# Second shared FFN: the table of expert slots summed by one-hot matmuls in PSUM in place of GpSimd scatters

## The chip, the core and the metric

The program runs on one core of a Trainium2 chip, as one launch. The metric is device time in microseconds (us) of one execution; less is better. Times given below are the median of several runs, or belong to the one execution that the hardware profiler recorded, which has a time of its own.

## The reference, cut to what matters

The network is attention, a dense-routed FFN, a second attention and a second FFN, over 4096 tokens of 512 channels. The change lies in the second FFN. It has 64 experts in 8 sets of 8; each token takes 6 of them, and each expert takes at most CAP = 96 tokens:

```python
scores = sigmoid(x @ gate_w)                       # [tokens, 64]
# best 4 of 8 sets (by their two best biased scores), then the best 6 experts in those
topk_w = 2.5 * scores[topk] / sum(scores[topk])
order = argsort(flat_e)                            # by expert, tokens in order
pos = arange - searchsorted(se, se)                # place of the token in its expert's list
slot = where(pos < CAP, pos, CAP)                  # CAP = 2 * (512 * 6 // 64) = 96
buf[expert, slot] = x[token]
h = silu(buf @ w_gate) * (buf @ w_up);  out = h @ w_down
routed[token] = sum over its experts of weight * out[expert, slot]
shared = (silu(x @ ws_gate) * (x @ ws_up)) @ ws_down
```

Each layer takes the layer-normalised rows and adds its result to the unnormalised ones.

## The kernel before, in words

The program is six stages, one after the other, each a block in which every engine runs its own list of instructions and waits on semaphores; a stage begins when all engines and all their DMAs of the last one are done. The stage of the change is `second_ffn_shared` (tiles named e_...), followed by `second_ffn_experts` (f_...).

**Work of the shared stage.** 32 tiles of 128 tokens are taken as 8 groups (GROUPS) of 4 tiles (GROUP). For a group g, x is loaded into `xt` (four groups fit), normalised by ScalarE into `xn` (`normalise`), stored to the DRAM rows `xs`, transposed by TensorE through `pj` and split into a high and a low float32r part by ScalarE and VectorE (`take_x`). `route` multiplies it by the gate weights (12 matmuls of 128x128x512), `route_back` turns the logits, `scores` takes the sigmoid, `choose` (VectorE, some 40 small instructions) finds the chosen experts and the weights, `counts` sums on TensorE how many earlier tokens chose each expert, and `place_slots` (VectorE) makes from that the slot number of each token and choice. `project` (3 times 12 matmuls), `silu`, `hidden`, `hidden_high`/`hidden_low`, and `output` (4 times 6 matmuls) are the shared FFN itself; `add_output` adds it to x and SP stores the rows.

**The table.** Which token stands in which of the 64 x 96 slots is a DRAM table of 6144 integers. It is first filled with padding ids (`empty`); then, for each group, GpSimd scatters 128 token ids at a time with an indirect DMA, once for each of the 4 tiles and 6 choices (`scatter`, lines 2120 to 2131), 192 DMAs in all. The expert stage reads the table, turns it, and gathers rows by it.

**The order of work** is written out by hand in each engine's loop over bodies g = 0 to 7. TensorE (lines 2228 to 2245): project(g) m = 0, 1, 2; transposes(g+2) for c = 0, 1; counts(g+1); transposes(g+2) for c = 2, 3; route(g+2); output(g,0), (g,1); route_back(g+2); output(g,2), (g,3). From body 6 on there is no group g+2, and only projects, counts and outputs are left. ScalarE (2320 to 2331): silu and hidden_high of both halves of g, take_x(g+2), take_logits(g+2), scores(g+2), root(g+3), normalise(g+3). VectorE (2509 to 2523): choose(g+1), hidden and hidden_low of g, take_x(g+2), place_slots(g+1), add_output(g,0..3), statistics(g+3). SP (2085 to 2098): store of the weights of g+1, loads of expert g into slot g of the weight rings, store of the out rows of g, store of `xn` of g+3, load of x of g+4. Ahead of the loops stand groups 0 and 1 (up to scores), place_slots(0) and the splits of the shared weights; project(0) waits for these splits.

**The rings** `wg_ring`, `wu_ring`, `wd_ring` have 8 slots of one expert each, 384 KB each a slot and ring. The shared weights first lie in slot 7. The expert stage needs one expert after another, from slot 0 on, and loads the next ones from ScalarE's queue.

## Time and profile before

| | us |
|---|---|
| median of 3 runs (2738.8 to 2746.65) | 2743.8 |
| the profiled execution, its own time | 2737.68 |
| its span | 2735.9 |
| TensorE busy in the span | 2378.3 (87%) |
| VectorE busy | 1368.9 (50%) |
| GpSimd busy | 1015.9 (37%) |
| ScalarE busy | 805.9 (29%) |
| shared stage of the second FFN, first and last DMA issue | 1997.88 and 2299.22 |
| expert stage, first DMA issue | 2312.28 |

Spans of matmuls overlap, since they are pipelined, and the end of a matmul is modelled. PE is TensorE, PEld its weight loads, DVE VectorE, ACT ScalarE, POOL GpSimd; SPq is the issue of a DMA by SyncE. PEclk is the clock granted to TensorE, as a share of full speed; its two levels are 1.2 GHz (0.5) and 2.4 GHz (1.0).

### The profile page before, as it was taken

What the parts mean: (1) busy time and instruction counts of PE and PEld (TensorE: products, weight loads), DVE (VectorE), ACT (ScalarE), POOL (GpSimd) and SP (SyncE); (2) the same over time, 40 slices, a digit from 0 to 9 for tenths busy, and PEclk for the clock granted to TensorE, in tenths of its full rate; (3) what the DMA queues carried; (4) which work ended last, traced back from release to release, by engine and by line L of the source; (5) the groups of instructions that cost most, each with busy time, mean ns of one, the idle gap of its engine ahead of it and who ended that gap; (6) DMA issues with size and microseconds to landing.
All of it is one profiled execution on the core that took longest, in us unless ns stands there. A gap on an engine that the chain in (4) does not pass through costs nothing. (4 is left out here: it accounts for less than half of the span.)

```text
span 2735.9 us, 37062 instructions
## 1 busy us (share of the span) xinstructions
PE 2378.3 (87%) x11745; PEld 1591.5 (58%) x11746; DVE 1368.9 (50%) x2585; ACT 805.9 (29%) x1530; POOL 1015.9 (37%) x1311
## 2 busy tenths in 40 slices
PE   6999999997799995999999689898648876888886
PEld 4566666664577774444444556666436553666664
DVE  5666666655543432222223397887946662222222
ACT  4545454552332321111112223232133330111110
POOL 1211212111112122455555354654317775444443
PEclk9999999998899998999999899999868886999998
DMA  3000000000555444555555201100034432899995
GB/s 108 1 32 31 31 31 15 15 16 32 151 109 79 115 63 126 115 89 89 91 90 83 65 31 47 38 31 31 16 132 116 131 116 84 221 252 247 252 258 113
DMA packets 137781, 252.77 MB, mean 92 GB/s; under 512 B 34464, under 2 KB 44064, under 8 KB 137696
## 3 DMA queue, kind: packets, MB, share of 16 engines
q1 hardware_dynamic: 79712, 120.94, 16.3%
q0 software_dynamic: 35584, 64.69, 12.9%
q10 hardware_dynamic: 22400, 66.07, 8.0%
q8 instruction: 46, 0.75, 0.1%
q14 instruction: 39, 0.32, 0.0%
HBM read 167.66 MB, written 83.98 MB: 92 GB/s over the span
## 5 line engine op out<-in xcount | busy, mean ns | idle before, releaser
L1314 PE MATMUL c_up<-w,c_xgT 128*128 x576 | 273.7, 598 | 1.6 <-ACT c_xgT L1341 1.6
L414 ACT ACTIVATE a_w<-a_sc,a_shift 128x256 f32<-128x256 f32 (+3 forms) x512 | 229.1, 534 | 147.3 <-PE a_sc L327 143.7
L257 POOL TENSOR_TENSOR a_carrier<-a_shift 128x1 f32<-128x1 f32 x128 | 42.1, 329 | 520.9 <-ACT a_w L414 520.9
L2129 POOL DMA_INDIRECT table<-e_token_now,e_slot_now x192 | 190.3, 991 | 58.7 <-issue 58.7
L1665 PE MATMUL d_qkv_p<-wq_h,d_xnT_h 128*128 128x512 f32 x368 | 162.2, 441 | 15.8 <-POOL d_xnT_l L1607 15.8
L1314 PEld LDWEIGHTS c_up<-w,c_xgT 128*128 128x128 f32 x576 | 104.6, 192 | 107.4 <-issue 107.4
L1687 PE MATMUL d_op<-d_wo,d_aoT 128*128 128x512 f32 x256 | 123.4, 627 | 30.8 <-ACT d_aoT L1755 30.8
L1666 PE MATMUL d_qkv_p<-wq_l,d_xnT_h 128*128 128x512 f32 x368 | 148.4, 403 | 0.0
L1667 PE MATMUL d_qkv_p<-wq_h,d_xnT_l 128*128 128x512 f32 x368 | 148.4, 403 | 0.0
L1299 PE MATMUL c_yp<-w,c_hT 128*128 x288 | 137.1, 599 | 5.3 <-DMA w<-in_w_down_dram 4.2
L1237 POOL TENSOR_TENSOR c_carrier<-ident 128x1 f32<-128x1 f32 x144 | 69.3, 481 | 191.8 <-DMA x<-c_y,c_ids 94.8
L2649 PE MATMUL f_yp<-wd_ring,f_hT 96*96 96x512 f32 x256 | 139.4, 672 | 0.9 <-DVE f_hT L2725 0.9
L2733 DVE TENSOR_SCALAR f_y<-f_yp,f_xg 96x512 f32<-96x512 f32 x64 | 47.8, 747 | 165.8 <-PE f_yp L2649 139.6
L1348 ACT ACTIVATE c_sil<-c_up 128x256 f32<-128x256 f32 x72 | 27.6, 384 | 345.8 <-PE c_up L1314 345.8
L1254 POOL DMA_INDIRECT x<-c_y,c_ids x72 | 115.0, 1598 | 34.7 <-issue 30.2
L270 PE MATMUL a_pj<-a_xh,a_w_h 128*128 128x512 f32 x256 | 108.7, 424 | 14.0 <-issue 12.4
L2662 PEld LDWEIGHTS f_up<-wg_ring,f_xgT 128*96 128x96 f32 x512 | 91.4, 179 | 44.5 <-issue 42.4
L814 POOL TENSOR_TENSOR b_carrier<-b_eps 128x1 f32<-128x1 f32 x8 | 1.5, 192 | 286.6 <-DVE b_slot_now L1040 286.6
L530 DVE RECIPROCAL a_sums<-a_sums 128x512 f32<-128x512 f32 x32 | 107.1, 3346 | 0.0
L1367 DVE TENSOR_SCALAR c_y<-c_yp,c_ids 128x512 f32<-128x512 f32 x72 | 54.0, 751 | 105.5 <-PE c_yp L1299 86.5
L1384 DVE TENSOR_TENSOR c_h<-c_sil,c_up 128x256 f32<-128x256 f32 x72 | 30.3, 421 | 150.7 <-ACT c_sil L1348 150.7
L2604 POOL DMA_INDIRECT out_dram<-f_y,f_ids x64 | 93.1, 1454 | 33.0 <-issue 14.3
(340 smaller groups left out, 5896.3 us busy)
## 6 DMA issues: line engine op xcount, KB each, us to landing
wg_ring<-in_w_gate_dram ACTq DMA_DIRECT2D x56, 384.0 KB, 4.0
wu_ring<-in_w_up_dram ACTq DMA_DIRECT2D x56, 384.0 KB, 5.3
wd_ring<-in_w_down_dram ACTq DMA_DIRECT2D x56, 384.0 KB, 6.7
x<-a_xt SPq DMA_DIRECT2D x8, 1024.0 KB, 4.3
b_xt<-x SPq DMA_DIRECT2D x8, 1024.0 KB, 5.6
rows<-b_xn SPq DMA_DIRECT2D x8, 1024.0 KB, 5.5
x<-b_xt SPq DMA_DIRECT2D x8, 1024.0 KB, 12.4
d_xt<-x SPq DMA_DIRECT2D x32, 256.0 KB, 2.8
```

Source lines behind the costliest of these rows:

```text
L270: pe.matmul(out, lh, rh, start=start, stop=False)
L414: nc.scalar.activation(w[:, s % W_RING, r, P * kc:SEQ], sc[:, r, P * kc:SEQ], ACT.Relu, bias=shift[:], scale=ATTN_SCALE).then_inc(sc_taken, 1)
L530: dve.reciprocal(sums[:], sums[:]).then_inc(inverse_ready, 1)
L1254: nc.gpsimd.indirect_dma_start(x2, bass.IndirectOffsetOnAxis(ap=ids[:, r, 0:1], axis=0), y[:, r % 2, :], None, compute_op=ALU.add).then_in ...
L1299: ins = pe.matmul(yp[:, p, :], hT[:, p, P * f:P * (f + 1)], w2[:, bass.ds(e * HC1 + f, 1), :].rearrange("p a c -> p (a c)"), start=(f == 0 ...
L1314: ins = pe.matmul(up[:, p, :], xgT[:, p, P * c:P * (c + 1)], w13[:, bass.ds(e * CC + c, 1), :].rearrange("p a f -> p (a f)"), start=(c == ...
L1665: pe.matmul(out, high, wq_h[:, c, cols], start=(c == 0), stop=False)
L1666: pe.matmul(out, high, wq_l[:, c, cols], start=False, stop=False)
L1667: ins = pe.matmul(out, low, wq_h[:, c, cols], start=False, stop=(c == CC - 1))
L1687: ins = pe.matmul(op[:, l % 2, :], aoT[:, l % 2, P * c:P * (c + 1)], w_o[:, c, :], start=(c == 0), stop=(c == CC - 1))
L2129: nc.gpsimd.indirect_dma_start(table, bass.IndirectOffsetOnAxis(ap=slot_now[:, at, i, k:k + 1], axis=0), token_now[:, at, i:i + 1], None, ...
L2649: ins = pe.matmul(yp[:, r % 2, :], hT[:, r % 2, CAP * f:CAP * (f + 1)], wd_ring[:, r % RING, f, :], start=(f == 0), stop=(f == 1))
```

## The change

The slot number s = 96 e + place is no longer computed. place = 8 a + b is split into its high part a (12 values) and low part b (8 values). For each half group (2 tiles) GpSimd writes, with 12 compares, one-hot rows over (a, e) for each of the 8 experts of a set (`in_a`), and ScalarE writes, with 8 Squares and then 2 Relus (`tokens_in`), rows over (b, e) that hold token + 1 where b is the place's low part and 0 elsewhere (`in_b`). TensorE sums in_a^T in_b over the tokens into a PSUM bank that stays for the whole stage, 8 matmuls of 128x96x64 a tile (`table_slots`), 256 in all. At the end VectorE keeps the entries of equal expert (`own_rows`) and SP stores the table with one DMA. The expert stage reads it in pieces of 8 entries, in another order, and puts padding ids where it is 0. The scatters and the first fill of the table are gone. `xn` now lies in slots 4 to 6 of `wu_ring`, so that the loads of experts 4 to 7 move from SP's bodies 4 to 7 to body 6; `lg` lies in the PSUM bank of `lgT`, and route waits for the scores of the group before. In TensorE's order table_slots(g,0) comes behind project(g), table_slots(g,1) ahead of output(g,0). In ScalarE's order tokens_in(g,1) comes ahead of take_logits, tokens_in(g+1,0) behind normalise, ahead of silu(g+1,0).

```diff
@@ -1896,7 +1896,12 @@
...
-NO_SLOT = 1.0e6
+LOW = 8
+HIGH = CAP // LOW
+CHOSEN = 8192.0
+ROUND = 1.5 * 2.0 ** 26
 RING = 8
...
@@ -1913,6 +1918,9 @@
         H2B = H2 - P
         TOP_SENT = 8 - TOP2
+        XN_AT = RING - 4
+        HALVES = 2
+        PAIR = GROUP // HALVES
         SET_SENT = 8 - TOP_SETS
@@ -1927,15 +1935,16 @@
...
-        empty = sb("e_empty", [E2, CAP], U32)
-        region = sb("e_region", [P, E2])
-        token_id = sb("e_token_id", [P, TILES])
+        token_up, token_down = (sb(f"e_token_{n}", [P, TILES]) for n in ("up", "down"))
+        low_bias = sb("e_low_bias", [P, LOW])
...
-        xn = sb("e_xn", [P, GROUP, C])
+        xn = wu_ring[:, XN_AT:RING - 1, :, :].rearrange("p r c f -> p (r c f)")[:, 0:GROUP * C]\
+            .rearrange("p (i c) -> p i c", i=GROUP)
...
@@ -1959,17 +1968,26 @@
...
-        fits = sb("e_fits", [P, GROUP, E2])
-        slot_top = sb("e_slot_top", [P, GROUP, 8])
-        slot_none = sb("e_slot_none", [P, GROUP, 8])
-        slot_now = sb("e_slot_now", [P, 2, GROUP, 8], U32)
-        token_now = sb("e_token_now", [P, 2, GROUP], U32)
+        rounded = weight
+        place_a = sb("e_place_a", [P, GROUP, E2])
+        place_b = sb("e_place_b", [P, GROUP, E2])
+        in_a = sb("e_in_a", [P, PAIR, SETS, HIGH, PER_SET], F32R)
+        in_b = sb("e_in_b", [P, PAIR, SETS, LOW, PER_SET], F32R)
+        own = sb("e_own", [CAP, PER_SET])
+        owned = sil[0:CAP, 0, :].rearrange("q (k b e) -> q k b e", k=SETS, b=LOW)
+        rows_of = sb("e_rows_of", [CAP, SETS, LOW])
...
-        lg = ps("e_lg", [P, GROUP, P])
+        lg = lgT[:].rearrange("p (i e) -> p i e", i=GROUP)
...
+        slots = ps("e_slots", [CAP, SETS, LOW, PER_SET])
...
@@ -2069,7 +2090,6 @@
...
             sp.wait_ge(set_up, SET_UP)
-            sp.dma_start(table.rearrange("(e s) one -> e (s one)", e=E2), empty[:]).then_inc(rows_set, 16)
...
@@ -2085,9 +2105,19 @@
             for g in range(GROUPS):
                 if g + 1 < GROUPS:
                     store_weights(g + 1)
-                if g == RING - 1:
+                if g < XN_AT:
+                    load_expert(g)
+                elif g == LAST - 1:
+                    sp.wait_ge(xn_stored, 16 * GROUPS)
+                    sp.wait_ge(pj_full, turn_use(LAST, CC - 1) + 1)
                     sp.wait_ge(w_split, 5)
-                load_expert(g)
+                    for e in range(XN_AT, RING):
+                        load_expert(e)
+                if g == LAST:
+                    sp.wait_ge(rows_ready, 1)
+                    sp.dma_start(table.rearrange("(a e k b) one -> (a e) (k b one)", a=HIGH, e=PER_SET, k=SETS),
+                                 rows_of[:].rearrange("q k b -> q (k b)")).then_inc(rows_stored, 16)
                 for i in (GROUP - 2, GROUP - 1):
                     sp.wait_ge(pj_taken[i % 2], out_use(g, i) // 2 + 1)
                 sp.dma_start(group_rows(out[0:TOKENS, :], g), group_tiles(g)).then_inc(x_stored, 16)
@@ -2111,33 +2142,21 @@
...
-            iota(empty[:], [[1, CAP]], TOKENS, 0)
-            iota(region[:], [[CAP, E2]], 1, 0)
-            iota(token_id[:], [[P, TILES]], 0, 1)
-            nc.gpsimd.memset(carrier[:], 0.0).then_inc(set_up, 1)
...
-            def scatter(g, at):
-                pool.wait_ge(slots_ready, g + 1)
-                pool.wait_ge(carried, g)
-                nc.gpsimd.tensor_tensor(carrier[:, 0:1], eps[:], eps[:], ALU.add).then_inc(carried, 1)
-                for i in range(GROUP):
-                    for k in range(TOP2):
-                        nc.gpsimd.indirect_dma_start(
-                            table, bass.IndirectOffsetOnAxis(ap=slot_now[:, at, i, k:k + 1], axis=0),
-                            token_now[:, at, i:i + 1], None, bounds_check=SLOTS2 - 1, oob_is_err=False)\
-                            .then_inc(scattered[at], 16)
-            scatter(0, 0)
-            scatter(1, 1)
-            with pool.Fori(1, GROUPS // 2) as n:
-                scatter(2 * n, 0)
-                scatter(2 * n + 1, 1)
-            for at in range(2):
-                pool.wait_ge(scattered[at], GROUPS // 2 * SCATTERS)
+            iota(token_up[:], [[P, TILES]], 1, 1)
+            iota(token_down[:], [[-P, TILES]], -1, -1)
+            for b in range(LOW):
+                nc.gpsimd.memset(low_bias[:, b:b + 1], (LOW - 1) / 2 - b).then_inc(set_up, 1)
+            for g in range(GROUPS):
+                pool.wait_ge(place_ready, g + 1)
+                for half in range(HALVES):
+                    n = g * HALVES + half
+                    if n > 0:
+                        pool.wait_ge(slots_full, n)
+                    places = place_a[:, PAIR * half:PAIR * (half + 1), :].rearrange("p i (e k) -> p i k e", k=SETS)
+                    for a in range(HIGH):
+                        ins = nc.gpsimd.tensor_scalar(in_a[:, :, :, a, :], places, LOW * a - CHOSEN, None, ALU.is_equal)
+                    ins.then_inc(a_ready, 1)
...
@@ -2163,7 +2182,7 @@
                 for c in (CC - 2, CC - 1):
                     pe.wait_ge(pj_taken[c % 2], turn_use(g, c) // 2 + 1)
                 if g > 0:
-                    pe.wait_ge(lgT_taken, g)
+                    pe.wait_ge(score_ready, g)
...
@@ -2171,8 +2190,6 @@
             def route_back(g):
                 pe.wait_ge(lgT_taken, g + 1)
-                if g > 0:
-                    pe.wait_ge(score_ready, g)
...
@@ -2190,6 +2207,18 @@
...
                 ins.then_inc(cnt_full, 1)
+            def table_slots(g, half):
+                pe.wait_ge(a_ready, g * HALVES + half + 1)
+                pe.wait_ge(b_ready, g * HALVES + half + 1)
+                for i in range(PAIR):
+                    t = half * PAIR + i
+                    for k in range(SETS):
+                        ins = pe.matmul(slots[:, k, :, :], in_a[:, i, k, :, :], in_b[:, i, k, :, :],
+                                        start=(g == 0 and t == 0 and k == 0), stop=(g == LAST and t == GROUP - 1),
+                                        skip_group_check=True)
+                ins.then_inc(slots_full, 1)
             def project(g, m):
@@ -2228,6 +2257,7 @@
             for g in range(GROUPS):
                 for m in range(3):
                     project(g, m)
+                table_slots(g, 0)
                 if g + 2 < GROUPS:
                     transposes(g + 2, 0)
                     transposes(g + 2, 1)
@@ -2237,6 +2267,7 @@
                     transposes(g + 2, 2)
                     transposes(g + 2, 3)
                     route(g + 2)
+                table_slots(g, 1)
                 output(g, 0)
                 output(g, 1)
                 if g + 2 < GROUPS:
@@ -2273,6 +2304,23 @@
...
+            def tokens_in(g, half):
+                n = g * HALVES + half
+                act.wait_ge(place_ready, g + 1)
+                if n > 0:
+                    act.wait_ge(slots_full, n)
+                places = place_b[:, PAIR * half:PAIR * (half + 1), :].rearrange("p i (e k) -> p i k e", k=SETS)
+                for b in range(LOW):
+                    ins = nc.scalar.activation(in_b[:, :, :, b, :], places, ACT.Square, bias=low_bias[:, b:b + 1])
+                ins.then_inc(b_steps, 1)
+                act.wait_ge(b_steps, n + 1)
+                for i in range(PAIR):
+                    t = slice(GROUP * g + half * PAIR + i, GROUP * g + half * PAIR + i + 1)
+                    ins = nc.scalar.activation(in_b[:, i, :, :, :], in_b[:, i, :, :, :].bitcast(F32), ACT.Relu,
+                                               bias=token_up[:, t], scale=token_down[:, t])
+                ins.then_inc(b_ready, 1)
...
@@ -2317,6 +2365,7 @@
             normalise(2)
             act.wait_ge(w_split, 5)
+            tokens_in(0, 0)
             for g in range(GROUPS):
                 for f in range(2):
                     silu(g, f)
@@ -2324,11 +2373,15 @@
                 if g + 2 < GROUPS:
                     for c in range(CC):
                         take_x(g + 2, c)
+                tokens_in(g, 1)
+                if g + 2 < GROUPS:
                     take_logits(g + 2)
                     scores(g + 2)
                 if g + 3 < GROUPS:
                     root(g + 3)
                     normalise(g + 3)
+                if g + 1 < GROUPS:
+                    tokens_in(g + 1, 0)
...
@@ -2445,38 +2498,38 @@
             def place_slots(g):
                 dve.wait_ge(cnt_full, g + 1)
+                middle = -(LOW - 1) / 2
...
                     steps.wait()
...
                                                  ALU.add))
                     steps.wait()
...
-                steps.mark(dve.scalar_tensor_tensor(out=fits[:], in0=place[:], scalar=float(CAP), in1=chosen[:],
-                                                    op0=ALU.is_lt, op1=ALU.mult))
-                steps.wait()
-                steps.mark(dve.tensor_tensor(place[:], place[:], region[:].unsqueeze(1).broadcast_to(G3), ALU.add))
-                steps.wait()
-                steps.mark(dve.tensor_tensor(place[:], place[:], fits[:], ALU.mult))
-                steps.wait()
-                carry(10)
-                for i in range(GROUP):
-                    ins = dve.max(slot_top[:, i, :], place[:, i, :])
-                steps.mark(ins)
-                steps.wait()
-                steps.mark(dve.tensor_scalar(slot_none[:], slot_top[:], 0.0, NO_SLOT, ALU.is_equal, ALU.mult))
-                steps.wait()
-                steps.mark(dve.scalar_tensor_tensor(out=slot_top[:], in0=slot_top[:], scalar=1.0, in1=slot_none[:],
-                                                    op0=ALU.subtract, op1=ALU.add))
-                steps.wait()
-                if g > 1:
-                    dve.wait_ge(scattered[g % 2], g // 2 * SCATTERS)
-                dve.tensor_scalar(token_now[:, g % 2, :], token_id[:, GROUP * g:GROUP * (g + 1)], 0.0, None, ALU.add)
-                dve.tensor_copy(slot_now[:, g % 2, :, :], slot_top[:]).then_inc(slots_ready, 1)
+                steps.mark(dve.scalar_tensor_tensor(out=place[:], in0=chosen[:], scalar=-CHOSEN, in1=place[:], op0=ALU.mult,
+                                                    op1=ALU.add))
+                steps.wait()
+                steps.mark(dve.tensor_scalar(rounded[:], place[:], ROUND, None, ALU.add))
+                steps.wait()
+                if g > 0:
+                    dve.wait_ge(a_ready, HALVES * g)
+                    dve.wait_ge(b_ready, HALVES * g)
+                steps.mark(dve.tensor_scalar(place_a[:], rounded[:], ROUND, None, ALU.subtract))
+                steps.wait()
+                dve.tensor_tensor(place_b[:], place[:], place_a[:], ALU.subtract).then_inc(place_ready, 1)
+            def own_rows():
+                dve.wait_ge(slots_full, HALVES * GROUPS)
+                steps.mark(dve.tensor_tensor(owned[:], slots[:], own[:].unsqueeze(1).unsqueeze(1)
+                                             .broadcast_to([CAP, SETS, LOW, PER_SET]), ALU.mult))
+                steps.wait()
+                dve.tensor_reduce(rows_of[:], owned[:], AX.X, ALU.add).then_inc(rows_ready, 1)
...
@@ -2517,6 +2571,8 @@
                         take_x(g + 2, c)
                 if g + 1 < GROUPS:
                     place_slots(g + 1)
+                else:
+                    own_rows()
                 for i in range(GROUP):
                     add_output(g, i)
                 if g + 3 < GROUPS:
@@ -2581,7 +2640,8 @@
...
-            sp.dma_start(ids_rows[:], table.rearrange("(e s) one -> e (s one)", e=E2)).then_inc(ids_loaded, 16)
+            sp.dma_start(ids_rows[:].rearrange("x (a b) -> x a b", a=HIGH),
+                         table.rearrange("(a x b) one -> x a (b one)", a=HIGH, b=LOW)).then_inc(ids_loaded, 16)
...
@@ -2747,10 +2809,15 @@
                     pick_ids(e + AHEAD + 1, (r + AHEAD + 1) % ROWS_RING, which == "first" and r < ROWS_RING - AHEAD - 1)
             dve.wait_ge(ids_loaded, 16)
-            dve.tensor_copy(ids_rows_f[:], ids_rows[:]).then_inc(ids_float, 1)
+            dve.wait_ge(padding_set, 1)
+            dve.scalar_tensor_tensor(out=ids_rows_f[:], in0=ids_rows[:], scalar=0.0, in1=padding[:], op0=ALU.is_equal,
+                                     op1=ALU.mult).then_inc(ids_steps, 1)
+            dve.wait_ge(ids_steps, 1)
+            dve.scalar_tensor_tensor(out=ids_rows_f[:], in0=ids_rows[:], scalar=1.0, in1=ids_rows_f[:], op0=ALU.subtract,
+                                     op1=ALU.add).then_inc(ids_float, 1)
...
-            dve.wait_ge(ids_steps, 1)
+            dve.wait_ge(ids_steps, 2)
             for e in range(AHEAD + 1):
                 pick_ids(e, e, True)
             turns(dve, expert)
```

## Rows read from the trace of the kernel before

**Rows 1.** Busy time in one stretch: start:end, us, busy and count per engine, PEclk, DMA

```profile
2183.00:2215.00 32.00, 24.88 (x108) 18.49 (x107) 21.48 (x84) 12.71 (x18) 22.36 (x25) 0.89 0.43 140
```

**Rows 2.** The page, costliest groups: the scatters

```profile
L2129 POOL DMA_INDIRECT table<-e_token_now,e_slot_now x192 | 190.3, 991 | 58.7 <-issue 58.7
```

**Rows 3.** Timeline of the stage's end: start us, us, engine, line, operation

```profile
2299.22 0.40 SPq L2093 DMA_DIRECT2D out_dram<-e_xt  x1
2299.94 0.97 POOL L2129 DMA_INDIRECT table<-e_token_now,e_slot_now  x1 [0.32 <-issue]
2312.28 0.47 SPq L2584 DMA_DIRECT2D f_ids_rows<-table  x1
```

**Rows 4.** DMA issues of the whole run: KB each, median us to landing

```profile
out_dram<-e_xt SPq DMA_DIRECT2D x8, 1024.0 KB, 4.4
...
f_ids_rows<-table SPq DMA_DIRECT2D x1, 24.0 KB, 2.1
b_wroute<-in_route_dram SPq DMA_DIRECT2D x1, 18.0 KB, 3.1
```

**Rows 5.** Timeline of VectorE: place_slots(0), the splits behind it, hidden(4,0)

```profile
2042.62 0.42 DVE L2449 TENSOR_SCALAR e_place<-e_cnt 128x256 f32<-128x256 f32 x1 [2.27 <-PE e_cnt L2189]
...
2046.03 1.02 DVE L2486 TENSOR_TENSOR e_wu_l<-wg_ring,e_wu_h 128x512 fp32r<-128x512 f32 x2
...
2194.61 0.68 DVE L2368 TENSOR_TENSOR e_sil<-e_sil,e_up 128x512 f32<-128x512 f32 x1
```

**Rows 6.** Groups of ScalarE by shape: busy us, mean ns, idle before

```profile
L2259 ACT ACTIVATE e_xn<-e_xt,e_offset,e_rstd 128x512 f32<-128x512 f32 x32 | 23.5, 804 | 3.5 <-DVE e_offset L2353 3.5
...
L2251 ACT ACTIVATE e_std<-e_mean_var,e_eps 128x4 f32<-128x4 f32 x8 | 2.4, 298 | 30.3 <-DVE e_mean_var L70 30.3
...
L1747 ACT ACTIVATE d_e<-d_s 128x128 f32<-128x128 f32 x4 | 1.2, 310 | 47.6 <-DVE d_s L1816 47.6
```

**Rows 7.** Timeline of ScalarE, body 4: normalise(7), silu(4,0), take_logits(6)

```profile
2186.58 2.93 ACT L2259 ACTIVATE e_xn<-e_xt,e_offset,e_rstd 128x512 f32<-128x512 f32 x4 [0.44 <-DVE e_offset L2353]
...
2190.82 0.60 ACT L2284 ACTIVATE e_sil<-e_up 128x512 f32<-128x512 f32 x1
...
2207.36 0.59 ACT L2269 COPY e_wroute<-e_lgT 128x512 f32<-128x512 f32 x1 [5.23 <-PE e_lgT L2147]
```

**Rows 8.** Timeline of TensorE: two of counts(7)'s 64-column matmuls, two passes each

```profile
2257.81 0.33 PE L2187 MATMUL e_cnt<-e_chosen,ones 128*128 128x64 f32 x2
2257.98 0.39 PE L2189 MATMUL e_cnt<-e_chosen,ones 128*128 128x64 f32 x2
```

**Rows 9.** Timeline of TensorE, body 4: transposes(6,0) and (6,2), output(4,0)

```profile
2190.52 1.03 PE L2158 MATMUL e_pj<-ident,e_xn 128*128 128x128 f32 x8
...
2199.53 1.97 PE L2158 MATMUL e_pj<-ident,e_xn 128*128 128x128 f32 x8 [4.07 <-DVE e_xnT_l L2359]
...
2207.16 0.39 PE L2145 MATMUL e_pj<-e_wd_h,e_hT_h 128*128 128x512 f32 x1
```

**Rows 10.** Busy time of TensorE and its granted clock: route(6), then body 6's outputs

```profile
2202.90:2207.10 4.20, 4.15 (x12) 0.64 0.02 4
2260.80:2273.40 12.60, 12.57 (x24) 0.50 0.14 41
```

**Rows 11.** Timeline, bodies 6 and 7: hidden_high(g,1), then the first output matmul

```profile
2259.39 0.61 ACT L2292 CAST e_hT_h<-e_sil 64x512 fp32r<-64x512 f32 x1 [0.87 <-DVE e_sil L2368]
...
2260.83 0.79 PE L2145 MATMUL e_pj<-e_wd_h,e_hT_h 128*128 128x512 f32 x1 [2.46 <-DVE e_hT_l L2373]
...
2285.25 0.61 ACT L2292 CAST e_hT_h<-e_sil 64x512 fp32r<-64x512 f32 x1 [0.76 <-DVE e_sil L2368]
...
2286.64 0.50 PE L2145 MATMUL e_pj<-e_wd_h,e_hT_h 128*128 128x512 f32 x1 [2.77 <-DVE e_hT_l L2373]
```

**Rows 12.** Groups of GpSimd by shape

```profile
L1623 POOL TENSOR_TENSOR d_q<-d_part 128x512 f32<-128x512 f32 x24 | 57.5, 2397 | 40.7 <-DVE d_part L1849 39.4
...
L58 POOL TENSOR_SCALAR_AFFINE_SELECT ones<-ones 128x128 f32<-128x128 f32 x1 | 0.3, 293 | 0.0
```

35 lines of the change are left out of this document (21 added, 14 removed).

## The prediction, written before the changed kernel was run

> **What bounds the kernel now.** I read the spans first, then busy time by stage, then the timelines of the stage that the diff touches. The whole span is 2735.9 us (2737.68 us with what lies around it). The diff touches the stage of the second shared FFN, from 1997.9 to 2312.3 us, and a little of the first microseconds of the expert stage behind it. In the full groups of that stage no engine is full: in 32 us TensorE works 25, VectorE 21.5, GpSimd 22 and ScalarE 13 [rows 1]. So the bound is a chain, and the timelines give it. TensorE: route(g+2), four outputs; then VectorE: last add_output, statistics(g+3), choose(g+1 of the next body), hidden, take_x; then route again. One turn takes some 33 us. TensorE's projects, first transposes and counts, and all of ScalarE's and GpSimd's work, lie beside it. GpSimd's 192 scatters cost 0.99 us each and 0.30 us of issue between them [rows 2], 31 us a group, but nobody in the loop waits for them; only the end of the stage does. The last out store is issued at 2299.22 and lands after some 4.4 us [rows 3, 4], so at about 2303.7; the last scatter is issued at 2299.94 and ends at 2300.9, yet the expert stage's first DMA goes out only at 2312.28 [rows 3]. That is 8.6 us in which only the last scatters drain.
>
> **What the change removes.** (a) The drain: with the scatters gone the stage ends with its out store. Gain 8.6 us. The table store replaces it, but is issued ahead of the last out store. (b) place_slots(0) stands in front of the weight splits that project(0) waits for; it runs from 2042.62 to 2046.03, 3.4 us [rows 5]. The new one is six instructions of the same shapes, without the four maxima and five short steps: some 2.2 us. Gain 1.2 us. In later groups place_slots lies in VectorE's wait for the outputs, so nothing more. (c) The 31 us of GpSimd a group: nothing, as nobody waited.
>
> **What it adds to ScalarE.** tokens_in is eight Squares of 128 elements and two Relus of 512, twice a group. An activation with pointer operands costs 0.804 us at 512 elements and 0.298 us at 4 [rows 6], so 0.42 us at 128; four in a row took 2.93 us [rows 7], 0.09 us less each than their durations. So 7 x 0.33 + 0.42, 0.2 us for b_steps, and 0.71 + 0.80: 4.4 us a half. Bounds: an Exp of 128 elements took 0.310 us [rows 6], which gives 3.5 us; no overlap at all gives 5.2 us. I take 4.4, as these ops have pointer operands too.
> The half tokens_in(g,1) is free in bodies 0 to 5: ScalarE idles 5.2 us before take_logits [rows 7]. That cover would be gone if a half took over 5.2 us. take_logits is queued behind it, and TensorE's route_back behind that, two outputs later. place_slots(g+1) now waits for its b_ready too, with add_output behind it: at 2208 and 0.8 us of its last two ops, ahead of the first output's end.
> The half tokens_in(g,0) stands between normalise and silu, where the cover is thinner. silu(4,0) ended at 2191.42 [rows 7] and hidden(4,0) began at 2194.61 [rows 5], when VectorE had finished choose: 3.2 us. 4.4 - 3.2 = 1.2 us late, on the chain; everything of the group follows. Five bodies (1 to 5) at 1.2 and body 0 at 0.9: 6.9 us. Body 6 has no normalise ahead of it: nothing. Each Square or Relu could need another table load; Copy and Identity need none here. The Trainium skill (ScalarE: Activation LUTs, Table sets: the hidden batching unit) has relu, copy and identity as fillers of every set. [...]
>
> **What it adds to TensorE.** 16 matmuls of 64 columns a half. Nearest row: counts' 64-column matmuls, two passes from 2257.81 to 2257.98 [rows 8], 0.085 us each at the full clock, and so 0.17 at half clock. 16 make 1.35 or 2.7 us. Bounds 1.0 us (columns and weights alone at 0.06 each) and 2.7.
> - table_slots(g,1) stands between route and output(g,0), on the chain. At output(4,0) the clock had just become full: its first matmul starts at 2207.16 [rows 9], behind a route at a mean of 0.64 [rows 10]. So 1.35 us in six bodies: 8.1 us.
> - table_slots(g,0) waits for b_ready, which comes 4.4 us after normalise: at 2193.9 against the end of project at 2190.52 [rows 9]. TensorE waits 3.4 us (clock down), then 2.7 us of slots, 2.0 of transposes, 3.4 of counts (8 matmuls in two passes each, 0.34 at half clock for 64 columns and more for the wider): 2202.0. The transposes behind it began at 2199.53 [rows 9], 2200.7 with ScalarE's delay. So 1.3 us more at worst, 0 at the full clock; I take 1.0 in bodies 1 to 5: 5 us. In body 0 project ends later against normalise: nothing.
> - Body 6 has no route, so no cover. hidden_high(6,1) ends at 2260.0 and the first output began at 2260.83 [rows 11]. Now tokens_in(6,1) comes first, to 2264.4, then 16 matmuls at half clock to 2267.1: 6.3 us.
> - Body 7 likewise: hidden_high(7,1) ends at 2285.86, output began at 2286.64 [rows 11]; now 2285.9 + 4.4 + 2.7 = 2293.0, and the first matmuls lose the full clock: 6.6 us.
>
> **GpSimd** does 12 compares of 128 elements a half. A contiguous affine select of 128x128 took 0.293 us [rows 12]: 3.5 us a half; twice that for strides is 7. Before body 7's second half it starts when table_slots(7,0) is done, at about 2285, and ends at 2288.5 to 2292, beside ScalarE's 2290.3. Nothing. VectorE's own_rows (two ops of 512, 1.4 us) runs while output(7,0) is made, and SP's last store, queued behind rows_ready, needs all four outputs anyway: nothing.
>
> **DMAs.** The loads of experts 4 to 7 wait for body 6 and go out there, 12 issues of some 0.5 us and 4.6 MB, at about 2257 to 2280; the expert stage, which starts at 2312 [rows 3], needs expert 4 only after four others. SP's body-6 store behind them has no waiter. Nothing. The table is read back in 768 pieces of 32 bytes where 64 were: a read of 512 pieces landed after 3.1 us, this one now after 2.1 [rows 4]; with one more VectorE op, 1.5 us (bounds 0.5 and 2.5).
>
> **Sum.** 6.9 + 8.1 + 5 + 6.3 + 6.6 - 1.2 - 8.6 + 1.5 = 24.6 us on the profiled execution, 2737.7 to 2762.3. That execution is 6.1 us under the median of the runs, 2743.8; on the median 2768. The low ends (tokens_in 3.5, slots 1.0, no queue behind them, read 0.5) give 0.3 x 6 + 6 x 1.0 + 3.7 + 3.7 - 1.2 - 8.6 + 0.5 = 5.9: 2750. The high ends (5.2; 2.7; 1.3) give 12 + 16.2 + 6.5 + 7.1 + 7.4 - 1.2 - 8.6 + 2.5 = 42: 2786.
>
> **Rivals.**
> 1. Faster: the new matmuls keep TensorE's clock up. The mechanism sits at the start of route and of the last two bodies' outputs. Route ran at a mean of 0.64 of full speed, body 6's outputs for 12.6 us at 0.50 [rows 10], although TensorE never paused in them. At full speed route's 12 matmuls take 2.8 us in place of some 4.8 (6 bodies: 12 us), the two last output stretches some 7.2 us (half of 12.6, and the starts) in place of 12.6 and 11.8 (10 us). Body 6's and 7's slots give back 2.7, the queue behind table_slots(g,0) 5, project(7) 1.8 and the second transposes 0.9 each, 5.4: another 15. 24.6 - 37 = -12: 2731. It decides where the granted clock at route's first matmul is 1.0. For: more matmuls in the gaps. Against: they are small, and now there is a wait of 3.4 us ahead of them, longer than the 2.5 us behind which body 6's outputs began at half speed. 0.12.
> 2. Hidden after all: tokens_in fits its 3.2 us and the slots are at their low end: 2746 to 2751, no change that shows. 0.13.
> 3. GpSimd late: in the second attention its 512-element adds took 2.40 us in the mean [rows 12], beside long VectorE ops, or 0.6 us for 128 elements. If a compare takes 0.9 us, a half takes 11 us: hidden in bodies 0 to 5, but body 6's slots wait to 2268.7 and body 7's to 2296: 10 us more, 2778. The Trainium skill (SBUF — State Buffer, SBUF: two separate sides) makes GpSimd and VectorE share a port pair as an exclusive lock, the loser waiting. By that rule VectorE could wait as well, in hidden_low with its two SBUF inputs, up to one compare each. 0.07.
> 4. The outputs go cold: table_slots(g,1) comes just before outputs that did not lift the clock by themselves in body 6. If they run at 0.50 in bodies 0 to 5, each loses 5.4 us: 32 more, 2800; in two bodies, 2779. 0.10.
>
> **Numbers.** The sum as it stands has 0.58: 2768. Range 2747 to 2787: it leaves out rival 1 and the far end of rival 4. A measurement of this kernel tells 0.3% (8 us) from no change. Faster 0.13, within 0.13, slower 0.74.
>
> **What would show it.** Right: the expert stage's table read within 1 us of the last out store's landing; Square at 0.3 to 0.4 us; table_slots(g,1) matmuls at 0.085 us between route and output; hidden(g,0) waiting about 1 us for ScalarE's silu; TensorE idle 4 to 6 us ahead of table_slots in bodies 6 and 7; period near 36 us. Wrong: silu ready before choose ends, or route at full clock from its first matmul, or a time under 2752.

## The result, and the profile after

The changed kernel takes 2791.2 us (median of 4 runs, 2783.5 to 2797.1) against 2743.1 for the kernel before in the same comparison: a ratio of 1.0172, 95% interval 1.0143 to 1.0201, or 48 us more. The profiled execution of after took 2792.46 us with a span of 2790.7, so 54.8 us over the span of before. Forecast were 2768 us in a range of 2747 to 2787: the side was right, the time is 23 us short.

The first view is the timeline of the stage's end, against [rows 3].

```profile
2346.61 0.33 SPq L2119 DMA_DIRECT2D table<-e_rows_of  x1
...
2358.41 0.39 SPq L2123 DMA_DIRECT2D out_dram<-e_xt  x1
2363.22 0.65 SPq L2643 DMA_DIRECT2D f_ids_rows<-table  x1
```

The last out store is followed by the table's read after 4.8 us where it was 13.1: the drain of the scatters is gone, 8.3 us. Everything else went the other way. Next, busy time by body (columns as in [rows 1]), each stretch from one out store to the next: bodies 1 to 7 of after,

```profile
2093.20:2134.00 40.80, 34.06 (x140) 25.11 (x139) 21.38 (x77) 22.55 (x38) 16.08 (x24) 0.76 0.32 110
2134.00:2169.50 35.50, 29.86 (x143) 22.33 (x143) 20.98 (x77) 22.76 (x38) 15.40 (x23) 0.89 0.37 126
2169.50:2211.40 41.90, 34.30 (x140) 24.83 (x139) 21.02 (x77) 22.63 (x38) 16.55 (x26) 0.78 0.32 107
2211.40:2252.10 40.70, 35.09 (x141) 26.07 (x141) 21.02 (x77) 22.60 (x38) 16.46 (x24) 0.75 0.24 81
2252.10:2288.10 36.00, 30.51 (x143) 23.69 (x143) 20.99 (x77) 25.00 (x46) 15.46 (x23) 0.88 0.18 63
2288.10:2322.10 34.00, 27.25 (x108) 19.45 (x107) 15.60 (x61) 14.92 (x27) 16.63 (x25) 0.70 0.56 174
2322.10:2358.40 36.30, 26.45 (x91) 18.19 (x90) 6.88 (x10) 7.35 (x14) 8.24 (x12) 0.64 0.08 30
```

and bodies 3, 6 and 7 of before:

```profile
2149.20:2183.00 33.80, 26.77 (x110) 19.83 (x109) 22.07 (x85) 12.72 (x18) 25.57 (x28) 0.85 0.45 133
...
2248.70:2274.30 25.60, 23.14 (x76) 15.49 (x75) 15.96 (x69) 2.42 (x4) 19.70 (x21) 0.73 0.30 93
2274.30:2299.20 24.90, 21.35 (x59) 13.39 (x58) 5.51 (x8) 2.42 (x4) 19.05 (x20) 0.71 0.30 91
```

Bodies 1 to 5 took 32.5 to 33.8 us each before. Now there are two kinds: 35.5 and 36.0 us at a mean clock of 0.89 and 0.88, and 40.7 to 41.9 us at 0.75 to 0.78. The last two bodies grew by 8.4 and 11.4 us. TensorE's timeline of body 4, one of the long kind, says why (compare [rows 9]):

```profile
2223.09 2.44 PE L2218 MATMUL e_slots<-e_in_b,e_in_a 128*96 128x64 f32 x16 [2.67 <-ACT e_in_b L2321]
2225.34 1.97 PE L2177 MATMUL e_pj<-ident,wu_ring 128*128 128x128 f32 x8
...
2230.68 1.04 PE L2177 MATMUL e_pj<-ident,wu_ring 128*128 128x128 f32 x8
2233.33 0.47 PE L2164 MATMUL e_lgT<-e_xnT_h,e_wr_h 128*128 128x512 f32 x1 [1.61 <-DVE e_xnT_l L2412]
...
2237.72 1.52 PE L2218 MATMUL e_slots<-e_in_b,e_in_a 128*96 128x64 f32 x16 [1.34 <-ACT e_in_b L2321]
2239.07 0.48 PE L2164 MATMUL e_pj<-e_wd_h,e_hT_h 128*128 128x512 f32 x1
2239.39 0.39 PE L2165 MATMUL e_pj<-e_wd_l,e_hT_h 128*128 128x512 f32 x1
...
2240.51 0.61 PE L2166 MATMUL e_pj<-e_wd_h,e_hT_l 64*128 64x512 f32 x1
2241.05 0.79 PE L2164 MATMUL e_pj<-e_wd_h,e_hT_h 128*128 128x512 f32 x1
```

Busy time of route(6), the first matmuls of output(4,0), and the rest of the four outputs:

```profile
2233.30:2236.40 3.10, 3.05 (x12) 2.18 (x12) 1.35 (x4) 3.07 (x8) 1.50 (x2) 1.00 0.00 0
2239.10:2240.40 1.30, 1.30 (x7) 0.85 (x7) 0.00 (x0) 0.25 (x1) 0.94 (x2) 1.00 0.00 0
2240.60:2251.30 10.70, 10.70 (x25) 5.76 (x23) 2.06 (x3) 1.67 (x2) 6.71 (x11) 0.50 0.00 0
```

route runs at a granted clock of 1.00 (2.4 GHz) from its first matmul and takes 3.05 us; [rows 10] had it at 0.64. Then TensorE pauses 1.34 us for ScalarE's half, does its 16 matmuls in 1.35 us, starts the outputs at 1.00, and after 1.4 us of them the clock is 0.50 (1.2 GHz) with no further pause. The four outputs take 12.3 us where they took 7.5. So it is in bodies 0, 1, 3 and 4. Body 5 has the same pause (1.32 us) and keeps the full clock. Body 2 keeps it too, but has no pause: there route runs its first 7 matmuls at half clock and ends behind ScalarE's half. A pause also stands ahead of route (1.61 us in the view above), and route runs at the full clock behind it.

ScalarE and VectorE in the same body (compare [rows 7] and hidden in [rows 5]):

```profile
2215.00 2.93 ACT L2290 ACTIVATE wu_ring<-e_xt,e_offset,e_rstd 128x512 f32<-128x512 f32 x4 [0.44 <-DVE e_offset L2406]
2217.84 3.56 ACT L2316 ACTIVATE e_in_b<-e_place_b,e_low_bias 128x128 fp32r<-128x128 f32 x8
2221.43 1.52 ACT L2321 ACTIVATE e_in_b<-e_in_b,e_token_up,e_token_down 128x512 fp32r<-128x512 f32 x2
2222.96 1.28 ACT L2332 ACT_TABLE_LOAD   x1
2224.26 0.60 ACT L2332 ACTIVATE e_sil<-e_up 128x512 f32<-128x512 f32 x1
...
2232.42 3.60 ACT L2316 ACTIVATE e_in_b<-e_place_b,e_low_bias 128x128 fp32r<-128x128 f32 x8
2236.06 1.52 ACT L2321 ACTIVATE e_in_b<-e_in_b,e_token_up,e_token_down 128x512 fp32r<-128x512 f32 x2
2237.48 0.56 ACT L2300 COPY e_wroute<-e_lgT 128x512 f32<-128x512 f32 x1
```

```profile
2224.89 0.69 DVE L2421 TENSOR_TENSOR e_sil<-e_sil,e_up 128x512 f32<-128x512 f32 x1 [1.87 <-ACT e_sil L2332]
```

A half of tokens_in takes 5.1 us. hidden waits 1.87 us for silu, and the second half ends at 2237.6, behind route's end at 2236.4: that is the pause ahead of the outputs. The last two bodies, GpSimd and TensorE:

```profile
2297.29 8.73 POOL L2158 TENSOR_SCALAR e_in_a<-e_place_a 128x128 fp32r<-128x128 f32 x12 [8.39 <-PE e_slots L2218]
...
2333.39 8.93 POOL L2158 TENSOR_SCALAR e_in_a<-e_place_a 128x128 fp32r<-128x128 f32 x12 [15.85 <-PE e_slots L2218]
```

```profile
2306.08 2.77 PE L2218 MATMUL e_slots<-e_in_b,e_in_a 128*96 128x64 f32 x16 [6.75 <-POOL e_in_a L2158]
2308.66 0.77 PE L2164 MATMUL e_pj<-e_wd_h,e_hT_h 128*128 128x512 f32 x1
...
2342.37 2.77 PE L2218 MATMUL e_slots<-e_in_b,e_in_a 128*96 128x64 f32 x16 [9.07 <-POOL e_in_a L2158]
```

GpSimd may start a second half only when TensorE has used up the first, and needs 8.7 to 8.9 us: TensorE waits 6.75 and 9.07 us for it ahead of the outputs.

**The sum on the profiled executions.** Bodies 0 to 5, counted from the stage's first load, took 286.0 us against 250.8, so 35.2 more: outputs 65.5 us against 45.7 (+19.8), pauses ahead of the second halves +6.8, the matmuls of those halves +8.8, the six routes 19.7 us against 30.0 (-10.3), and 10.1 left over. silu's 1.9 us in five bodies would make 9.5 of it; no run shows that these 10.1 us are silu's. Bodies 6 and 7: +19.8. Drain: -8.3. The expert stage took 427.5 us in place of 423.6 (+3.9), of which 0.8 stand ahead of its first gather. The stages before the diff took 4.2 more; their code is the same in every variant, and over all profiled executions this stage's first load goes out between 1995.4 and 2004.1 us. Together 54.8.

### The profile page after: what moved, and what is told of

Same layout as the page of the kernel before. It is cut to its first block and busy times, and to the rows that moved or that the text cites. A ratio compares the mean times of both kernels' runs of the same rounds, so it can differ in the third digit from the quotient of the medians.

```text
span 2790.7 us, 37490 instructions
## 1 busy us (share of the span) xinstructions
PE 2427.5 (87%) x12001; PEld 1631.3 (58%) x12002; DVE 1365.3 (49%) x2525; ACT 885.1 (32%) x1690; POOL 945.5 (34%) x1310
## 5 line engine op out<-in xcount | busy, mean ns | idle before, releaser
L2158 POOL TENSOR_SCALAR e_in_a<-e_place_a 128x128 fp32r<-128x128 f32 x192 | 130.0, 677 | 209.0 <-PE e_slots L2218 152.2
L2763 ACT ACTIVATE f_sil<-f_up 96x192 f32<-96x192 f32 x64 | 20.9, 327 | 285.7 <-PE f_up L2724 285.7
L2724 PE MATMUL f_up<-wg_ring,f_xgT 128*96 128x192 f32 x512 | 105.8, 355 | 1.3 <-ACT f_xgT L2757 1.3
```

The costliest lines, as they stand in the source:

```text
L2158: ins = nc.gpsimd.tensor_scalar(in_a[:, :, :, a, :], places, LOW * a - CHOSEN, None, ALU.is_equal)
L2724: ins = pe.matmul(up[:, r % 2, H2 * k:H2 * (k + 1)], xgT[:, r % 2, CAP * c:CAP * (c + 1)], w[:, r % RING, c, :], start=(c == 0), stop=(c = ...
```

## The experiments

Two theories at first. A: the time is lost to TensorE's clock in the outputs, and to pauses that bring it down. B: it is lost to the added work itself and to waits for ScalarE and GpSimd. The first three variants leave work out, so their sums are not the table; they store fixed row numbers in its place, and the expert stage still has full experts to work on. A ratio stands against the kernel before in the same comparison; "less than after" is between the medians. The edits are cut to the lines that matter, and "..." marks a cut.

**One matmul of 16.**

```
+                whole = g == 0 and half == 0
-                for i in range(PAIR):
-                    for k in range(SETS):
+                for i in range(PAIR if whole else 1):
+                    for k in range(SETS if whole else 1):
```

> Leaves out 15 of the 16 one-hot matmuls of every half behind the first one (all waits stay), and the table holds fixed row numbers in place of the sum. Theory A (the extra time is mostly the outputs at half clock in four more bodies, brought by the work and the waits ahead of them): the matmuls' own 1.4 us in bodies 0 to 5 and 2.5 us in the last two go, 13 us, and with less work ahead of them the outputs keep the full clock in more bodies, 5 us each: 2755 to 2770. Theory B (it is the waits for ScalarE and GpSimd): only the 13 us go, 2778, and the outputs run at half clock in as many bodies as now.

Measured 2756.8 us, 1.0051 (1.0033 to 1.0069): 34 us less than after. The matmuls' own time explains 13 of that. None of the six full bodies has its outputs at half clock, periods are 34.0 to 35.3 us. Here the routes of bodies 1 to 5 start at half clock (6 to 11 of their 12 matmuls) and end behind ScalarE's half, so that no pause stands ahead of those outputs. A stands; but the edit took away the matmuls and, in five bodies, the pause as well, so which of the two does it is open here.

**Two compares of 12.**

```
-                    for a in range(HIGH):
+                    for a in range(2 if n else HIGH):
```

> Leaves out 10 of GpSimd's 12 compares of every half behind the first one; the table holds fixed row numbers. If GpSimd decides only in the last two bodies, where it ended 1.5 and 3.4 us behind ScalarE: 5 us less than the changed kernel, 2786. If its compares also slow ScalarE or VectorE down (Squares of 0.44 us beside them), those get shorter everywhere and it is 2775 or less.

Measured 2784.7 us, 1.0168 (1.0128 to 1.0207); its runs lie between 2776 and 2797, and the intervals of the two overlap. The trace decides: body 6 32.7 us in place of 34.0, body 7 32.2 in place of 36.3, 5.4 us as expected. The rest is not shortened: the Squares take 524 ns in the mean (530 with 12 compares), a compare 722 ns (671). So the compares do not slow ScalarE down. Outputs at half clock in two of the six bodies, both with the pause.

**One Square of 8.**

```
-                for b in range(LOW):
+                for b in range(1 if n else LOW):
```

> Leaves out 7 of ScalarE's 8 Squares of every half behind the first one; the table holds fixed row numbers. A half takes 2 us in place of 5.1. If ScalarE's half is what makes silu late (1.9 us in bodies 1 to 5), and what the slots wait for (1.3 us before the outputs in bodies 0 to 5): 17 us less, 1.5 more in body 6, so 2772; if its waits are also what lets the clock fall in the outputs, 5 us more in each of four bodies: 2752. If ScalarE was covered, as in a rival of the prediction, nothing: 2791.

Measured 2763.3 us, 1.0065 (1.0040 to 1.0090): 28 us less than after, between the two numbers. No pause ahead of the second halves, no body at half clock; that is some 27 us. silu is in time too, and yet nothing comes of it in the time: the routes now take 4.5 us in place of 3.05.

**The second matmuls behind output 1.**

```
-                table_slots(g, 1)
                 output(g, 0)
                 output(g, 1)
+                table_slots(g, 1)
```

> The second half's one-hot matmuls move from in front of output 0 to behind output 1; nothing is left out. The wait of 1.3 us ahead of the outputs goes in six bodies (8 us), and in the last two bodies the outputs start 8 and 9 us earlier with 2.6 to 3.2 us of matmuls and waits inside them: 20 us less, 2771, if the clock falls in the outputs as often as now. If it was the wait and the small matmuls ahead of the outputs that brought the half clock, 5 us more in each of four bodies: 2751.

Measured 2749.1 us, 1.0025 (1.0011 to 1.0040): 42 of the 48 us come back with nothing left out. Periods are 33.7 to 34.1 us, all 24 output matmuls of each of six bodies run at full clock, the last bodies take 28.2 and 32.2 us. The busy time of one body's outputs with the 16 matmuls inside:

```profile
2205.90:2214.80 8.90, 8.90 (x46) 5.62 (x44) 2.70 (x5) 4.78 (x6) 3.41 (x6) 1.00 0.00 0
```

This is beyond what I gave the clock case, by 2 us. In the profiled execution 31.7 us of it lie in bodies 0 to 5 (254.3 us in place of 286.0) and 9.9 in the last two.

**Two tiles for ScalarE, so that silu is in time.**

```
-        in_b = sb("e_in_b", [P, PAIR, SETS, LOW, PER_SET], F32R)
+        in_b = [sb(f"e_in_b{n}", [P, PAIR, SETS, LOW, PER_SET], F32R) for n in range(HALVES)]
...
                 if g + 2 < GROUPS:
                     take_logits(g + 2)
+                if g + 1 < GROUPS:
+                    tokens_in(g + 1, 0)
+                if g + 2 < GROUPS:
                     scores(g + 2)
...
-                if g + 1 < GROUPS:
-                    tokens_in(g + 1, 0)
```

> Nothing is left out. ScalarE's one-hot tile stands twice, one for each half; the half of the next group's first two tiles moves from between normalise and silu to between take_logits and scores, the second half's matmuls stand behind output 1, and in the last group the first half's stand ahead of the third project (four tiles of choose move into ring space to make room). Against the variant whose second matmuls stand behind output 1 (2749.1): if silu, late by some 1.9 us for ScalarE's half in six bodies, is on the chain, 11 us go; in the last body GpSimd starts sooner, 5 us: 2733. Rival: VectorE's choose ends only just before silu would, and the matmuls in the outputs decide: 2745.

Measured 2755.0 us, 1.0032 (1.0019 to 1.0045): no gain on the variant with silu late (the one before, 1.0025), and both numbers, 2733 and 2745, missed. hidden no longer waits for silu, but TensorE, with its early work done at full clock, now stands idle just ahead of the second transposes:

```profile
2205.63 1.97 PE L2183 MATMUL e_pj<-ident,wu_ring 128*128 128x128 f32 x8 [4.30 <-DVE e_xnT_l L2423]
2209.04 0.76 PE L2170 MATMUL e_lgT<-e_xnT_h,e_wr_h 128*128 128x512 f32 x1 [1.45 <-DVE e_xnT_l L2423]
```

Transposes of 1.97 us in place of 1.04 and routes of 4.4 in place of 3.05: 2.3 us, against the 1.9 that silu gave. The period is 34.1 us, no shorter than with silu late. In the variant with silu late, bodies 1 to 5, and in bodies 1, 3, 4 and 5 of after, TensorE pauses 2.6 to 3.8 us for ScalarE ahead of the first half's slots, its work at half clock fills the slack behind that, and route gets the full clock. In body 2 of after this pause was 1.67 us, those slots ran at the full clock, and route began at half clock.

**The second matmuls behind output 1, with the wait alone.**

```
+                if g + 2 < GROUPS:
+                    pe.wait_ge(b_ready, g * HALVES + 2)
                 output(g, 0)
                 output(g, 1)
                 table_slots(g, 1)
```

> The variant whose second matmuls stand behind output 1 (2749.1), with one wait more: TensorE waits ahead of output 0 until ScalarE has done the half (some 1.3 us, as in the changed kernel), in bodies 0 to 5. No work is added. If the wait behind a route at the full clock is what drops the clock in the outputs, some of the six bodies run them at half clock, 5 us each: 2765 to 2785. If it is the small matmuls between route and output that do it, only the wait itself is paid, 8 us: 2757.

Measured 2766.1 us, 1.0073 (1.0059 to 1.0088). In the profiled execution four bodies have the pause (1.2 to 1.35 us; route ends late enough in two others), and one of the four falls to half clock:

```profile
2216.96 0.51 PE L2164 MATMUL e_pj<-e_wd_h,e_hT_h 128*128 128x512 f32 x1 [1.24 <-ACT e_in_b L2323]
...
2218.76 0.54 PE L2164 MATMUL e_pj<-e_wd_h,e_hT_h 128*128 128x512 f32 x1
2219.09 0.62 PE L2165 MATMUL e_pj<-e_wd_l,e_hT_h 128*128 128x512 f32 x1
```

So the clock can fall behind a wait without any added work. One body of four is too few to say that it does so less often than with wait and matmuls together (6 of 9).

**The changed order without the wait.** This tells pause and small matmuls apart. It stands on the kernel with two tiles; the lines are against the changed kernel.

```
+                if 0 < g < LAST - 1:
+                    pe.wait_ge(b_ready, HALVES * g + 2)
                 table_slots(g, 0)
...
                     route(g + 2)
                 table_slots(g, 1)
                 output(g, 0)
...
-                tokens_in(g, 1)
+                if g == 0:
+                    tokens_in(0, 1)
                 if g + 2 < GROUPS:
                     take_logits(g + 2)
+                if g + 1 < GROUPS:
+                    tokens_in(g + 1, 0)
+                if g + 2 < GROUPS:
                     scores(g + 2)
                 if g + 3 < GROUPS:
                     root(g + 3)
                     normalise(g + 3)
                 if g + 1 < GROUPS:
-                    tokens_in(g + 1, 0)
+                    tokens_in(g + 1, 1)
```

> TensorE's order is the changed kernel's: the second half's 16 matmuls stand between route and output 0. ScalarE has two one-hot tiles and makes both halves ahead (one between take_logits and scores, one between normalise and silu, where silu stays as late as in the changed kernel), and table_slots of the first half waits for the second half's tile too, so that TensorE's pause of 3.8 us ahead of it and the half clock up to route stay as they are. Only the wait of 1.3 us ahead of the second half is gone, in bodies 1 to 5; body 0 keeps it. If that wait is what brings the half clock in the outputs: none of the five at half clock, 7 us of waits and some 16 us of clock less than 2791: 2766 to 2772. If the small matmuls between route and outputs bring it without a wait: only the 7 us, 2784, with two or more of the five at half clock.

Measured 2763.2 us, 1.0084 (1.0053 to 1.0116): 28 us less than after, 24 by the ratios, and so the side of the pause. In the profiled execution it all lies in bodies 0 to 5 (257.3 us in place of 286.0); the last two keep 34.0 and 36.6 us. TensorE's timeline of body 4, and the busy time of its outputs:

```profile
2209.68 0.47 PE L2170 MATMUL e_lgT<-e_xnT_h,e_wr_h 128*128 128x512 f32 x1 [1.61 <-DVE e_xnT_l L2424]
...
2212.55 1.47 PE L2224 MATMUL e_slots<-e_in_b,e_in_a 128*96 128x64 f32 x16
2213.85 0.48 PE L2170 MATMUL e_pj<-e_wd_h,e_hT_h 128*128 128x512 f32 x1
```

```profile
2213.80:2221.40 7.60, 7.60 (x32) 4.34 (x31) 2.07 (x3) 7.52 (x13) 6.66 (x10) 1.00 0.00 0
```

The same route at full clock, the same 16 matmuls between, no pause, and none of the six bodies falls to half clock. So the matmuls ahead of the outputs do no harm beyond their 1.35 us; it takes the pause. Counted over all profiled executions: of 14 bodies with a pause of 1.2 to 1.5 us between a route at full clock and the outputs, 7 fell to half clock (4 of 5 in after, 2 of 4 with two compares, 1 of 4 with the wait alone, 0 of 1 with one matmul). Of the 70 without it none fell. In 51 of these route began at half clock; the 19 with a route at full clock are the fair comparison, and 5 of them are this kernel's. The pause is not enough by itself: in all 33 bodies with a route at full clock TensorE had also stood idle for 1.45 to 1.61 us just ahead of route, and route kept the full clock. What fell is what came behind the second pause; whether the first has a part in it no run tells.

**Edits to the last body.** The last group's second matmuls go one output later, and own_rows behind add_output 2, so that output 2 no longer waits for it; without and with the two tiles.

```
-                else:
-                    own_rows()
                 for i in range(GROUP):
+                    if g == LAST and i == GROUP - 1:
+                        own_rows()
                     add_output(g, i)
...
                 output(g, 1)
-                table_slots(g, 1)
+                if g < LAST:
+                    table_slots(g, 1)
...
                 output(g, 2)
+                if g == LAST:
+                    table_slots(g, 1)
                 output(g, 3)
```

> The variant whose second matmuls stand behind output 1 (2749.1), with those of the last group one output later and the summing of the table behind add_output 2, so that output 2 no longer waits for them. In that variant the last body's outputs took 18.9 us where the kernel before took 11.8: 2.6 of it are the matmuls, 2.2 the wait for GpSimd and 2 the late add_output. Those 4 us go: 2745. If the last matmuls then end behind the out store, nothing.

> The two-buffer variant (2755.0) with the same edit to the last body; there no wait for GpSimd is left, so 2 us go: 2753.

Measured 2746.7 us, 1.0011 (0.9997 to 1.0025), and 2751.9 us, 1.0029 (1.0015 to 1.0042). The last body falls from 32.2 to 27.7 us, and from 32.5 to 30.1. The first of them is the best version with the matmuls (2745 expected); against the kernel before it is not to be told from no change. None was faster than before.

**A pause moved ahead of counts.**

```
                 pe.wait_ge(chosen_ready, g + 1)
                 if g > 0:
+                    pe.wait_ge(h_ready, g * 2 - 1)
```

> The two-buffer variant with the edited last body and one wait more: counts also waits until the first half of hidden is done. TensorE has some 4 us to spare there; the wait only moves its pause from behind counts to in front of it, so that counts, transposes and route follow each other. If the pause just ahead of the transposes is what lets route start at half clock (6 of its 12 matmuls, 1.4 us, and 0.9 us of transposes), the period falls from 34.1 to about 32.5 in six bodies: 9 us less than its control, 2744. If the pause does as much harm earlier, or counts come too late for the transposes: the control or some us above it, 2753 to 2760.

Measured 2750.3 us, 1.0023 (1.0010 to 1.0037), the control (2751.9, 1.0029) within its interval; periods stay at 34.2 us and the routes of bodies 1 to 5 start at half clock for 7 or 8 matmuls. A pause placed there did not buy the full clock for route. Missed, and why is open.

**The parts by themselves, on the kernel before.** The last group's scatters left out; and the normalised rows in the ring with the four experts loaded in body 6.

```
-            with pool.Fori(1, GROUPS // 2) as n:
+            with pool.Fori(1, GROUPS // 2 - 1) as n:
                 scatter(2 * n, 0)
                 scatter(2 * n + 1, 1)
+            scatter(GROUPS - 2, 0)
```

> The kernel before without the last group's 24 scatters (its tokens miss in the table). If the end of the stage waits for those scatters alone, as the prediction's first term has it, the table is read some 4.8 us behind the last out store in place of 13.1: 8 us less, 2735. If the queue's other work ends as late, less than 3 us.

```
-        xn = sb("e_xn", [P, GROUP, C])
+        XN_AT = RING - 4
+        xn = wu_ring[:, XN_AT:RING - 1, :, :].rearrange("p r c f -> p (r c f)")[:, 0:GROUP * C]\
+            .rearrange("p (i c) -> p i c", i=GROUP)
```

> The kernel before with one part of the change alone: the normalised rows stand in the expert ring, and experts 4 to 7 are loaded together in body 6. The prediction has it at nothing: 2743 within 4 us. Rival: the 12 issues and 4.6 MB in body 6 hold up the last out stores or expert 4: 3 to 10 us more.

The first: 2734.2 us, 0.9951 (0.9935 to 0.9967), and the table is read 4.8 us behind the last out store where it was 13.1. The second: 2746.9 us, 1.0001 (0.9990 to 1.0012), nothing to within 3 us. Its one profiled execution had all six routes at half clock from end to end (32.8 us against 30.0) and bodies 0 to 5 at 255.5 us against 250.8; whether that belongs to the edit is open.

## Why the prediction was short by half

By its own steps, each with what it measured:

- **The drain, 8.6 us:** 8.3 in the trace, and shown alone. The ring and the loads at nothing: right within the 3 us that the medians can tell. place_slots(0) at 2.2 us: 2.2 (2046.75 to 2048.93). The table's read: 1.5 summed, 0.8 found ahead of the first gather.
- **tokens_in at 4.4 us a half:** 5.1. The Squares follow each other at 0.44 us where I had 0.33 from an estimate of overlap; my upper bound of 5.2 was nearly it. silu is late by 1.9 us and not 1.2.
- **"The half tokens_in(g,1) is free":** the step that failed first. It fits the 5.2 us ahead of take_logits, but TensorE was now queued behind it in front of the outputs (table_slots(g,1) waits for it), and I set no price on route ending sooner. It cost 1.3 to 1.4 us in five bodies.
- **table_slots at 0.085 us a matmul, 1.35 on the chain:** right (2237.72 to 2239.07).
- **The queue behind table_slots(g,0), 5 us:** wrong in sign. The pause of up to 3.8 us and the work at half clock behind it ended in time, and route then ran at full clock in five of six bodies: 10.3 us gained. This is rival 1's mark (full clock at route's first matmul), without its result.
- **The outputs' clock:** the step that cost most, 19.8 us in the profiled execution. I had it as rival 4, but gave as its cause the small matmuls ahead of the outputs; the changed order without the wait shows that those alone do nothing, and that it takes the pause. As rival 4 was set against rival 1, not beside it, neither its 5.4 us a body (measured 4.4 to 5.9) nor the number of bodies (four) came into the sum.
- **Bodies 6 and 7, 6.3 and 6.6 us:** 8.4 and 11.4. GpSimd's compare takes 677 ns in the mean, so a half takes 8.7 to 8.9 us and ends behind ScalarE: rival 3's mechanism, below its 0.9 us. It started in body 7 where I put it, 0.6 us ahead of ScalarE's half, but my upper bound for it was 7 us. Two compares in place of 12 gave back 5.4 us.

So the mechanisms of three rivals came together, and I had treated them as exclusive. Put right term by term: 24.6, plus 19.8 for the clock, 6.8 for the pauses, 6.9 for the last bodies, 0.7 for the matmuls, 4.4 for silu and what is left over, less 10.3 for the routes, 5 for the queue and 0.4 for drain and read, is 47.5 us of the 54.8 between the profiled executions. The other 7.3 are 4.2 in the stages ahead and 3.1 in the expert stage behind its first gather. Whether these 3.1 belong to the change is open: that stage took 423.6 to 426.1 us in the three profiled executions with the old table, 422.6 us in one with the new table and 426.3 to 432.4 in the ten others. So it is in part luck that 47.5 stands so near to the 48 between the medians. The place of 16 matmuls is worth 42 us of the 48, and the variant at 1.0011 cannot be told from the kernel before.

Two rules of the Trainium skill were drawn on. By ScalarE: Activation LUTs, section Table sets: the hidden batching unit, cheap functions such as relu, copy and identity stand in every set. The trace agrees for Relu, and shows the same for Square: no load stands ahead of either, the 1.28 us loads remain those of Silu, Sigmoid and Sqrt, 21 in the whole stage both before and after. By SBUF — State Buffer, section SBUF: two separate sides, a GpSimd instruction excludes some VectorE instructions at a shared port pair: those in a two-port mode, and those with two SBUF inputs where the GpSimd instruction reads SBUF. The trace agrees as far as it goes; the same two instructions of place_slots, first with GpSimd idle, then beside its compares:

```profile
2047.46 0.42 DVE L2513 SCALAR_TENSOR_TENSOR e_place<-e_chosen,e_place 128x256 f32<-128x256 f32 x1
2047.92 0.29 DVE L2516 TENSOR_SCALAR e_weight<-e_place 128x256 f32<-128x256 f32 x1
...
2301.24 0.52 DVE L2513 SCALAR_TENSOR_TENSOR e_place<-e_chosen,e_place 128x256 f32<-128x256 f32 x1
2301.79 0.55 DVE L2516 TENSOR_SCALAR e_weight<-e_place 128x256 f32<-128x256 f32 x1
```

They lose 0.10 and 0.26 us here. Of the second one's eight executions three took 0.45 to 0.57 us, all beside compares, and five 0.29 to 0.30; with two compares in place of 12 all eight took 0.29 to 0.30. VectorE's next step of place_slots had to wait for the slots until 2306.11 us in any case, so nothing on the chain hangs on them.

**Open:** why, of bodies with the same pause, one keeps the full clock and the next does not; why a pause ahead of route left the clock full in 33 bodies and a second one behind it did not in 7 of 14; and why the pause ahead of counts bought nothing.

## What to carry to other kernels

Put small matmuls that wait for another engine behind work that has no such wait, not between two long stretches on the chain: here the place was worth 42 us. In that better place bodies 0 to 5 were still 3.5 us and the last two 9.9 us longer than before in the profiled execution, against 8.3 that the scatters' drain gave back. Price every new wait of TensorE at its length and at the clock of what follows, and let the cases with such prices stand together in the sum when nothing makes them exclusive. An earlier result on another engine gains only if TensorE does not spend it by going idle and coming back at half clock.

## What the hardware showed that I had not expected

- A pause of 1.2 to 1.5 us behind 3 us of matmuls at full clock was followed in 7 of 14 bodies by half clock, within 3 us of work resumed, which TensorE then ran through without a stop: 12.3 us for 24 matmuls in place of 7.5. Without the pause none of 70, 19 of them behind a route at full clock. A pause of 1.45 to 1.61 us just ahead of route left it at full clock in all 33 of these bodies.
- Squares of 128 elements with strided rows on both sides and a pointer operand follow each other at 0.44 us; a GpSimd compare of 128 elements with strided rows takes 0.68 to 0.72 us, against 0.29 us for the affine select in [rows 12].
